# Three reorderings around a mixture-of-experts loop and the projections that open a selective scan

### What does this kernel compute?

```python
x = x + attention(layernorm(x))
# experts: 32 large ones (96 wide), top 4 per token, and 16 small ones (128 wide), one per pair of large ones
w, sel = top4(softmax(h @ gate_w.T))
y = sum_e cw_large[:, e] * (silu(h @ Wg[e].T) * (h @ Wu[e].T)) @ Wd[e]     # and 0.05 * the same with the small experts
x = x + y
# Mamba, forward and backward in time
h = gelu(layernorm(x) @ w_in.T + b_in)
xi, z = split(h @ in_w.T)               # 512 + 512 features
xi = silu(conv4(xi) + conv_b)           # 4 taps along time
dtr, B, C = split(xi @ xproj_w.T)
dt = softplus(dtr @ dt_w.T + dt_b)
h_t = exp(dt_t * A) * h_(t-1) + dt_t * x_t * B_t ; y_t = h_t . C_t + D * x_t
```

### What does the change do?

- Expert loop: the transpose of `a` runs two steps behind gate/up (one before), and down three steps behind (two before). `a` has three buffers instead of two, `y` eight instead of four; both get memory of their own. The scatter of tile t waits on GpSimd for the scatter of tile t-4; ScalarE's copy into `y` waits for that of tile t-8 (t-4 before). `xg` has eight buffers, six gathers stay in flight.
- The four loads of half 1's result rows are issued once half 0's four loads have landed.
- Front of the scan: TensorE does all four x blocks of half 0 before half 1's turning and its multiplication by `w_in`. ScalarE takes all four x blocks, then loads the gelu table, then copies half 1's turned features and applies gelu. Before, the gelu table was loaded ahead of the x blocks.

```diff
@@ experts
-YB = 4
+YB, YBUF = 4, 8
+GATHERED = 6
+AB = 3
-    XG = 6
+    XG = 8
-    a = c.over("a", [P, 2, 2, P], g.feat)
+    a = c.sb(ctx, "a", [P, AB, 2, P])
-    y = c.over("y", [P, YB, D], g.feat, skip=4 * 1024)
+    y = c.sb(ctx, "y", [P, YBUF, D])
@@ scalar, copy_y
-                if t >= YB:
-                    e.wait_ge(s_sc[t % YB], 16 * (t // YB))
+                if t >= YBUF:
+                    e.wait_ge(s_sc[t % YB], 16 * ((t - YBUF) // YB + 1))
@@ scalar, the loop
-            for s in range(TILES + 2):
+            for s in range(TILES + 3):
                 if s < TILES:
                     silu(s)
-                if 0 <= s - 1 < TILES:
-                    copy_a(s - 1)
+                if 0 <= s - 2 < TILES:
+                    copy_a(s - 2)
                 if s + 2 < TILES:
                     copy_x(s + 2)
-                if 0 <= s - 2:
-                    copy_y(s - 2)
+                if 0 <= s - 3:
+                    copy_y(s - 3)
@@ vector, hidden
-                if t >= 2:
-                    e.wait_ge(s_ta, t - 1)
+                if t >= AB:
+                    e.wait_ge(s_ta, t - AB + 1)
@@ gpsimd, scatter
+                if t >= YB:
+                    e.wait_ge(s_sc[t % YB], 16 * (t // YB))
@@ tensor, the loop
-            for s in range(TILES + 2):
+            for s in range(TILES + 3):
                 if s < TILES:
                     gate_up(s)
-                if 0 <= s - 1 < TILES:
-                    turn_a(s - 1)
+                if 0 <= s - 2 < TILES:
+                    turn_a(s - 2)
                 if s + 2 < TILES:
                     turn_x(s + 2)
-                if 0 <= s - 2:
-                    down(s - 2)
+                if 0 <= s - 3:
+                    down(s - 3)
@@ mamba, sync
                 for j in range(TOPK):
+                    e.wait_ge(s_ys[j], 16)
+                for j in range(TOPK):
                     e.dma_start(sc.parts[1][:, j, :, :], ...
@@ mamba, scalar
                 root(1)
-                e.preload_act_table_set("gelu_and_others")
...
-                take(0)
-                take(1)
+                for m in range(DB):
+                    take(m)
+                e.preload_act_table_set("gelu_and_others")
                 features(1)
                 gelu(1, 0)
-                take(2)
                 gelu(1, 1)
-                take(3)
                 e.preload_act_table_set("silu_and_others")
@@ mamba, tensor
                 for m in range(DB):
-                    if m == 2:
-                        turn(1)
                     if m >= 2:
-                        inputs(1, m - 2)
                         e.wait_ge(s_tap, m - 1)
                     else:
                         e.wait_ge(s_h, m + 1)
                     whole(in_rows(e, 0, m, XB[m % 2], s_x))
+                turn(1)
+                for m in range(KC):
+                    inputs(1, m)
```

More of the change, by code:

```diff
@@ L858, in copy_y @@
                 e.wait_ge(s_d, t + 1)
-                if t >= YB:
-                    e.wait_ge(s_sc[t % YB], 16 * (t // YB))
-                e.activation(y[:, t % YB, :], yps[:, t % 2, 0:D], ACT.Copy).then_inc(s_yc, 1)
+                if t >= YBUF:
+                    e.wait_ge(s_sc[t % YB], 16 * ((t - YBUF) // YB + 1))
+                e.activation(y[:, t % YBUF, :], yps[:, t % 2, 0:D], ACT.Copy).then_inc(s_yc, 1)
             copy_x(0)
             copy_x(1)
-            for s in range(TILES + 2):
+            for s in range(TILES + 3):
                 if s < TILES:
                     silu(s)
-                if 0 <= s - 1 < TILES:
-                    copy_a(s - 1)
+                if 0 <= s - 2 < TILES:
+                    copy_a(s - 2)
                 if s + 2 < TILES:
                     copy_x(s + 2)
-                if 0 <= s - 2:
-                    copy_y(s - 2)
+                if 0 <= s - 3:
+                    copy_y(s - 3)
             load_rows(e, range(TOPK // 2, TOPK))
@@ L1032, in hidden @@
                 if t == 0:
-                    e.wait_ge(s_z, 3)
-                if t >= 2:
-                    e.wait_ge(s_ta, t - 1)
+                    e.wait_ge(s_z, 1 + AB)
+                if t >= AB:
+                    e.wait_ge(s_ta, t - AB + 1)
                 ul, us = (BOTH - SHIFT, CINTER) if second(t) else (0, SHIFT + CINTER)
-                e.scalar_tensor_tensor(a[:, b, 0, 0:INTER], gups[:, b, ul:ul + INTER], w1, si[:, b, 0:INTER],
+                e.scalar_tensor_tensor(a[:, t % AB, 0, 0:INTER], gups[:, b, ul:ul + INTER], w1, si[:, b, 0:INTER],
                                        ALU.mult, ALU.mult)
-                e.scalar_tensor_tensor(a[:, b, 1, :], gups[:, b, us:us + CINTER], w2, si[:, b, INTER:],
+                e.scalar_tensor_tensor(a[:, t % AB, 1, :], gups[:, b, us:us + CINTER], w2, si[:, b, INTER:],
                                        ALU.mult, ALU.mult).then_inc(s_a, 1)
@@ L1107, in _ @@
             e.wait_ge(s_lg, 1)
-            for b in range(2):
+            for b in range(AB):
                 e.memset(a[:, b, 0, INTER:], 0.0).then_inc(s_z, 1)
@@ L1123, in scatter @@
                     e.wait_ge(s_ri, 1)
+                if t >= YB:
+                    e.wait_ge(s_sc[t % YB], 16 * (t // YB))
                 e.indirect_dma_start(dram["ys"], bass.IndirectOffsetOnAxis(ap=ri[:, t:t + 1], axis=0),
-                                     y[:, t % YB, :], None).then_inc(s_sc[t % YB], 16)
-            for t in range(XG):
+                                     y[:, t % YBUF, :], None).then_inc(s_sc[t % YB], 16)
+            for t in range(GATHERED):
                 gather(t)
[L1129 to L1133, removed]
+            for s in range(TILES + 4):
+                if s + GATHERED < TILES:
+                    gather(s + GATHERED)
+                if 0 <= s - 4:
+                    scatter(s - 4)
             e.memset(wm[:, 0, 0, 0:1], 0.0)
@@ L1211, in turn_a @@
                 for k in range(2):
-                    mm = e.transpose(aps[:, t % 2, k * P:(k + 1) * P], a[:, t % 2, k, :], g.ident[:, :])
+                    mm = e.transpose(aps[:, t % 2, k * P:(k + 1) * P], a[:, t % AB, k, :], g.ident[:, :])
                 mm.then_inc(s_ta, 1)
```

### Where does the old version spend its time?

One profiled execution on the slowest core, in us unless ns is written; L12 is line 12 of the kernel. 1 busy time (PEld: TensorE's weight loads), 2 busy tenths in 40 slices (PEclk: granted clock), 3 DMA queues, 4 the chain that ended last, 5 costly groups with the idle time before them and its releaser, 6 DMA issues. The chain is left out here.

```text
span 959.2 us, 12146 instructions
## 1 busy us (share of the span) xinstructions
PE 808.5 (84%) x3140; PEld 450.9 (47%) x3140; DVE 769.3 (80%) x1273; ACT 545.3 (57%) x1299; POOL 645.5 (67%) x441
## 2 busy tenths in 40 slices
PE   4888975798989995497989779898998978787898
PEld 2566653465656563243443234343443523232686
DVE  3688867677769886857889988999989999999743
ACT  1588854344434443377777786667666776552342
POOL 3188840476867674028999979999899999995000
PEclk9899987699999998697999979999899989989899
DMA  3000025597869943605656545656456566651001
GB/s 113 1 1 1 0 89 234 219 422 276 286 216 333 332 138 122 188 15 148 152 171 178 164 135 139 176 150 172 127 152 159 149 156 154 174 154 67 1 1 44
DMA packets 66301, 141.68 MB, mean 148 GB/s; under 512 B 11648, under 2 KB 22272, under 8 KB 64064
## 3 DMA queue, kind: packets, MB, share of 16 engines
q1 hardware_dynamic: 56960, 118.14, 41.1%
q0 software_dynamic: 6048, 18.59, 5.6%
q10 hardware_dynamic: 3232, 4.26, 1.3%
HBM read 129.92 MB, written 11.04 MB: 147 GB/s over the span
## 5 line engine op out<-in xcount | busy, mean ns | idle before, releaser
L2006 POOL TENSOR_TENSOR uB<-u,rows_B 128x1024 f32<-128x1024 f32 x127 | 298.2, 2358 | 0.2 <-DVE da L2223 0.2
L2243 PE MATMUL ya<-hV,ident 128*128 128x512 f32 x320 | 180.8, 653 | 47.6 <-DVE hV L2125 38.4
L2223 DVE TENSOR_TENSOR_SCAN da<-da,uB 128x512 f32<-128x512 f32 x160 | 193.2, 1220 | 15.5 <-ACT da L2110 14.9
L2016 POOL TENSOR_TENSOR hP<-hS,rows_C 128x512 f32<-128x512 f32 x96 | 122.1, 1272 | 25.1 <-DVE hS L2220 12.0
L2220 DVE TENSOR_TENSOR_SCAN hS<-da,uB 128x512 f32<-128x512 f32 x96 | 115.9, 1208 | 16.3 <-ACT da L2110 10.2
L2243 PEld LDWEIGHTS ya<-hV,ident 128*128 128x128 f32 x320 | 58.5, 200 | 139.7 <-DVE hV L2125 89.4
L1117 POOL DMA_INDIRECT xg<-x_rows,li x63 | 71.9, 1141 | 61.7 <-DVE li L984 24.0
L1203 PE MATMUL gups<-wring,xT 128*128 128x448 f32 x252 | 106.8, 546 | 1.0 <-issue 1.0
L2125 DVE TENSOR_TENSOR hV<-da,rows_C 128x512 f32<-128x512 f32 x160 | 106.5, 666 | 0.2 <-DMA rows_C<-bc_rows 0.2
L2243 PE MATMUL ya<-hP,ident 128*128 128x512 f32 x192 | 100.3, 604 | 0.0
L2109 ACT ACTIVATE da<-zero 128x2 f32<-128x2 f32 x160 | 27.6, 172 | 116.1 <-DVE hV L2125 115.5
(11 more groups left out here) (400 smaller groups left out, 1559.5 us busy)
## 6 DMA issues: line engine op xcount, KB each, us to landing
rows_B<-bc_rows SPq DMA_DIRECT2D x128, 256.0 KB, 3.7
rows_C<-bc_rows SPq DMA_DIRECT2D x128, 256.0 KB, 4.3
wring<-in_moe_own SPq DMA_DIRECT2D x31, 704.0 KB
wring<-in_moe_two SPq DMA_DIRECT2D x16, 1024.0 KB, 7.9
rows_sum<-y_rows SPq DMA_DIRECT2D x6, 512.0 KB, 8.4
lut_i<-in_lut_idx SPq DMA_DIRECT2D x1, 2160.0 KB, 9.0
x_rows<-xnw ACTq DMA_DIRECT2D x1, 1280.0 KB, 5.1
x<-in_x SPq DMA_DIRECT2D x4, 256.0 KB, 3.6
```

Of the source, the lines that this page charges most:

```text
L2006: e.tensor_tensor(uB[:, r % UPAIRS, :, :], u[:, d:d + 2, :], RB[:, r % BROWS, :].unsqueeze(1).broadcast_to([P, 2, HALF]), ALU.mult).then_i ...
L2016: e.tensor_tensor(hP[:, k % PBUF, :], hS[:, k % HBUF, :], RC[:, row % CROWS, :], ALU.mult).then_inc(s_hp, 1)
L2223: e.tensor_tensor_scan(a[:, way], a[:, way], uB[:, r % UPAIRS, b, way], 0.0, ALU.mult, ALU.add).then_inc(s_sc, 1)
L2243: return e.matmul(ya[n % 2][:, :], g.ident[:, :], at, start=False, stop=False, skip_group_check=True).then_inc(done, 1)
```

### How fast was the old version?

| | before |
|---|---|
| median of 3 runs | 958.37 us |
| the profiled execution's own time | 960.87 us |
| its span | 959.2 us |
| TensorE (PE) busy | 808.5 us, 84% |
| VectorE (DVE) busy | 769.3 us, 80% |
| GpSimd (POOL) busy | 645.5 us, 67% |
| ScalarE (ACT) busy | 545.3 us, 57% |
| DMA, whole span | 141.68 MB, mean 148 GB/s |

### What was expected?

The prediction took the loop to be close to TensorE's limit, with stalls on the path, and ScalarE's order to set the scan's front. It summed -6 + 0.4 - 1.5 + 2.5 = -4.6 us to 953.8 us, range 949 to 959 us.

### What happened to the run time?

The kernel needs nearly the same time, 0.48% more.

The change made the kernel slower: 963.37 us against 958.48 us (medians of 21 runs each), a ratio of 1.0048 with a 95% interval of 1.0034 to 1.0061. The range of 949 to 959 us missed it, and so did the direction.

What follows compares the result with a forecast made beforehand.

Steps and rivals of the forecast that it cites:

- -6 us in the expert loop: Expert loop: one more step of distance hides most stalls from VectorE's late a, of 12 us stalls; 6 us off.
- +0.4 us for its longer drain: End of the expert loop: the longer drain gives 0.4 us back.
- -1.5 us for the result rows: Result rows: loading half 1's later lets half 0's land sooner; 1.5 us off the additions' 1.97 us wait.
- +2.5 us in the front of the scan: Front of the scan: ScalarE's longer row of work moves the silu table load some 2.5 us later.
- the silu table load at about 420.5 us: Front of the scan: load moves from 417.62 to about 420.5 us, behind gelu table load, feature copies, w_in products and gelus.
- Deeper y buffers: Expert loop: they keep ScalarE from waiting for scatters; no size of their own, counted with the loop's 6 us.

### Why was the prediction wrong?

The forecast was 953.8 us, made of four terms: -6 us in the expert loop, +0.4 us for its longer drain, -1.5 us for the result rows, +2.5 us in the front of the scan. The measured change is +4.9 us (958.48 to 963.37 us, ratio 1.0048, interval 1.0034 to 1.0061). All four terms came out on the slow side of their sizes, and the front and the loop missed by the most, about 3 us each.

**The main cause of the slowdown is the new front of the scan.** With the new front alone on the old kernel the time rose by a ratio of 1.0064 (956.01 to 961.94 us). With the old front put back into the changed kernel it was 0.9969 of the old kernel's (952.55 us). In the traces the way from VectorE's first convolution tap to the silu of xi grew from 11.80 to 17.35 us, and what follows waits for that silu: the first product u of the scan began at 441.09 us instead of 435.11 us.

**The first step that failed: the front was sized at 2.5 us and cost 5.55 us in the trace, since the sum left out that the new chain lowers TensorE's clock.** The mechanism named was right: ScalarE's queue, not VectorE's taps, sets the front, and a 1.28 us gelu table load, two feature copies, two w_in products and two gelus now stand in a row between the last x block and silu. The prediction put the silu table load at about 420.5 us, some 7.5 us behind the last x block (near 413 us). Its working isn't written out, but the length fits products at full clock: from the gelu to the silu table load it was 7.06 us with four useless matmuls in TensorE's gap, which keep its clock up, and 9.90 us in the changed kernel (413.71 to 423.61 us). (420.5 us is 2.9 us behind the 417.62 us of before, not 2.5; that slip is small.) Without the clock's part this chain costs 2.72 us. But the same chain leaves TensorE idle for 3.53 us. The granted clock fell to 0.50 there, and the two w_in products that ScalarE then waits for took 3.78 and 2.97 us where the old trace has 1.98 and 1.88 us. The four useless matmuls kept the clock at 1.00 and took 2.83 us off the way. The Trainium skill says in TensorE: Matmul & The Clock Gate, section Part 1: The HAM clock gate, that the throttled state is the default and activity releases it; the trace agrees, 1.00 before the idle time and 0.50 behind it. The old trace held the warning: behind 2.92 us of idle time before the first x block its clock was 0.65 in the mean over 4 us.

**The gelu table load was moved from a place where it cost nothing.** It had lain in ScalarE's wait for the first x block. Put back there, with all else new, it took 2.71 us off the way to silu (14.64 us): 1.43 us for the load and the gaps around it, and 1.28 us since TensorE's idle time became shorter and the clock was back for the second product. The Trainium skill, ScalarE: Activation LUTs, section What ACT_TABLE_LOAD costs, gives 1283 ns for the load, and the traces show 1.28 us; the drain of about 1380 ns that it adds to every switch isn't seen here, where the load starts 0.02 us behind the activation before it and the feature copy 0.02 us behind the load (413.71 + 1.28, then 415.01 us).

**The expert loop's 6 us: the number was too high, and the reason was wrong.** The prediction held that VectorE, with one or two table steps between tiles, delivers a late now and then. With 75 of the 80 table steps left out, VectorE was busy 3.45 us in a stretch of 20 us, the transpose waited 13.0 us for a (6.5 us before), and the kernel got slower (ratio 1.0054). It is ScalarE that is late: in that run a silu started at 217.02 us for a gate/up that was over before 214 us, and a waits for it. In the changed kernel the wait of the transpose for a left the list, and waits of 2.8, 2.1 and 1.5 us for ScalarE's other outputs came in: the copies xT (turned rows), aT (turned a) and y. A step more of distance between silu and the transpose gives slack to a alone, while xT and gups still have two buffers each; that this is why the stalls moved to the other copies is argued, and no run gave those more buffers. From the first gate/up to the last copy into y, the four profiles with the new loop took 194.8, 187.6, 188.4 and 190.9 us, and two with the old loop 195.2 and 191.9 us. The means differ by 3.1 us, less than the profiles of one kind do among themselves. By the times, loop and row loads together gain a ratio of 0.9969 (0.9943 to 0.9996), about 3 us. So the loop most likely gave half of the 6 us.

**In the loop, too, the clock had a part that the prediction left out.** Each of the four profiles with the new loop has one place where TensorE waits (twice close together, for 0.79 and 1.01 us at the least, or once for 4.94 us at the most) and works at half clock behind it; in three of them one gate/up took 3.32 to 3.35 us there instead of 1.67 us. At the longest of these waits four of ScalarE's instructions in a row had begun after 4.59, 1.77, 1.78 and 1.73 us of idle time. The mean clock of the 20 us around the place is 0.83 or 0.91, so by an estimate from these rows the lowered clock cost 3.4 or 1.8 us at most, 2.6 us in the mean. The two profiles with the old loop have no such place. With the old loop and the weight loads cut there is one (0.91), so the greater distance needn't be the reason; no run tells.

**Deeper y buffers, the other reason given for the loop,** did what was said of them: ScalarE's copies into y waited 6.0 us, in six waits, for scatters to land in the old trace, and at most 1.1 us in each of the four traces with the new loop. No run shows what that is worth in time.

**The drain** was predicted at 0.4 us. From the last gate/up's end to the first load of result rows it was 7.1 to 7.3 us in the four profiles with the old loop and 8.6 us in the four with the new one, 1.3 us more; about 0.6 us of it lies behind the last copy into y (3.9 and 4.5 us), the rest is inside the loop times above.

**The result rows' 1.5 us were nothing.** The prediction took the 1.97 us of waiting before the last three additions for the price of half 1's traffic. With half 1's loads held back until half 0's had landed it was 1.88 us, and 8.42 us from first issue to the additions against 8.58 us. The two halves hardly hindered each other: half 1's four issues had been stretched over 3.86 us (2.01 us after), as if they queued behind half 0's. Nor did the delay cost anything: VectorE's four additions for half 1 still ran back to back, in 5.21 us.

The traces give, with these sizes, -3.1 us for the loop up to the last copy, +0.6 us behind it, -0.2 us for the result rows and +5.6 us for the front, 2.9 us in all; the ratios of the new front alone (1.0064) and of the changed kernel with the old front (0.9969) give 1.0033, 3.2 us, and 4.9 us were measured, with an interval down to 3.3 us. Part of the rest may lie behind the front, where the change touches nothing: from the first u to the end the three profiles with loop and front old took 523.5 to 524.1 us, the one with the new front alone 525.2 us and the four with the new loop 525.0 to 526.0 us. No run separates the reasons for that.

### What carries over to other kernels?

When a change makes TensorE wait for some 3 us in a place where it had not, as here, the first matmuls behind the wait must be costed at half clock as well, beside the sum with the durations of the old trace; the old trace may already hold a wait of that length to read the price from. A ScalarE table load that hides in a wait is free until it is moved into a chain; look for the wait that hides it before moving it. More distance in a software pipeline gives slack only to the output that it stands behind: follow the wait back (a was late because silu was) until an instruction whose own inputs are ready, and ask what else that engine delivers. Fewer waits aren't always a shorter loop: a rare long one that lowers the clock can eat the gain. And compare stages over several profiles: of the same loop one profile showed 194.8 us and another 187.6 us.

### What did the runs show of the hardware that had not been expected?

- An idle time of TensorE of 3.53 us halved its clock for more than 5 us of work behind it, and the two products there took 2.9 us longer than at full clock; one of 2.89 us did so for one product (3.54 us, the next 1.88 us). Four useless matmuls, 3.60 us, avoided it at next to no cost: the products began 0.69 us behind the start of the first feature copy, 0.65 us without them.
- The clock fell inside the busy expert loop too: behind two waits of 1.14 and 1.73 us, one shortly after the other, it was 0.50 from 338 to 340 us, and one gate/up took 3.35 us instead of 1.67 us. All four profiles with the new loop have such a place, the two with the old loop unaltered none; one with its weight loads cut has one.
- ScalarE is late in the loop with inputs ready: in one trace three instructions in a row began after idle times of 2.25, 1.08 and 1.05 us, and the stalls came back about every 12.8 us in that stretch. Neither VectorE's load (15 us or 3.45 us busy in 20) nor the weight traffic (DMA share 0.61 or 0.34 from 260 to 280 us) took them away. The cause is open.
- The loop got slower, 200.1 us against 192 to 195 us, with less work on VectorE. This too stays unexplained.
